# The inverse standard deviation of LayerNorm: ten VectorE steps against a Ln and an Exp on ScalarE

### What is the reference?

```python
def _layernorm(x, axis=-1, eps=1e-5):
    m = jnp.mean(x, axis=axis, keepdims=True)
    v = jnp.var(x, axis=axis, keepdims=True)
    return (x - m) / jnp.sqrt(v + eps)
...
# x: (16, 2048, 1024) float32
x = x + _layernorm(_L0_attn_ref(_layernorm(x, axis=-1), w_q, w_k, w_v, w_u, b_u), axis=-1)
x = x + _layernorm(_L0_ffn_ref(_layernorm(x, axis=-1), ...), axis=-1)
```

### What does the change do?

In the tiles of the first normalization (`emit_ln_tile_bf`), in the two of the up-projection and in B1, the inverse standard deviation is computed on ScalarE as exp(-0.5 ln(var + eps)). VectorE keeps the statistics and the negated mean. The 32 normalizations of the final stage keep the steps on VectorE. `emit_small_ln` is a function that the kernel already had.

```diff
@@ emit_ln_tile_bf
-    emit_rsqrt_dve(P, B, par4)
+    P.op("vector", lambda v: v.tensor_scalar(nm[:], mv[:, 0:1], -1.0, None,
+                                             ALU.mult), inc="ve")
+    P.wait("scalar", "ve")
+    P.op("scalar", lambda sc: sc.activation(rs[:], mv[:, 1:2], AF.Ln,
+                                            bias=B["eps"][:, 0:1]), inc="se")
+    P.wait("scalar", "se")
+    P.op("scalar", lambda sc: sc.activation(rs[:], rs[:], AF.Exp, scale=-0.5),
+         inc="ve_rs")
     if pend is not None:
         pend()
     P.wait("gpsimd", "ve_rs")
@@ the up-projection, in emit_attention
-                nm, rs = emit_small_ln_dve(P, B, st,
-                                           lambda po=po: PA[:, po:po + 1024])
+                nm, rs = emit_small_ln(P, B, st,
+                                       lambda po=po: PA[:, po:po + 1024])
@@ B1, in emit_ffn
-            nm, rs = emit_small_ln_dve(P, B, par, lambda: B["x1"][:])
+            nm, rs = emit_small_ln(P, B, par, lambda: B["x1"][:])
             if pend is not None:
                 pend()
```

### What did one profiled run look like?

The page is one execution under the profiler, slowest core; times in us unless marked ns, Lnnn a source line. Parts: engine busy times, 40 slices in busy tenths (PEclk is TensorE's granted clock), DMA queues, the critical chain, the costliest instruction groups (busy, mean ns, idle before and its releaser), DMA issues.

```text
span 7227.6 us, 91317 instructions; the slowest of 8 cores (7214.7 to 7227.6 us)
## 1 busy us (share of the span) xinstructions
PE 4736.0 (66%) x31972; PEld 3002.7 (42%) x31972; DVE 2786.5 (39%) x8034; ACT 1267.1 (18%) x1898; POOL 488.2 (7%) x399
## 2 busy tenths in 40 slices
PE   3857667575858585766767584858573332799964
PEld 2534343434434343434344443434341111688831
DVE  4252524343342424252434334242422225333368
ACT  1212121203031221212120303121120001222211
POOL 3010101000010101010100001010100001000012
PEclk8868777686868686877768686868685555899986
DMA  4010101101010101010100101010101123100034
GB/s 99 1 56 2 54 20 37 36 21 48 9 56 1 56 1 56 1 56 15 41 31 26 48 9 56 1 56 1 56 1 67 70 77 128 46 13 16 10 120 160
DMA packets 95117, 299.53 MB, mean 41 GB/s; under 512 B 14800, under 2 KB 14800, under 8 KB 94672
## 3 DMA queue, kind: packets, MB, share of 16 engines
q1 hardware_dynamic: 90000, 285.30, 11.8%
q0 software_dynamic: 4672, 8.39, 0.8%
HBM read 268.49 MB, written 33.55 MB: 42 GB/s over the span
## 4 chain that ended last, share of the span: by engine, by line
PE 50%; DVE 24%; issue 10%; DMA 6%; ACT 6%; DVEq 2%; POOL 1%; SPq 1%; ACTq 0%; POOLq 0%
PE PA L438 13%; PE PB L455 12%; PE PB L770 5%; PE PB L516 5%; PE PB L759 4%; ACT ex L552 3%; PE PB L481 3%; PE PA L532 3%; DVE bnb L297 3%; PE PA L649 2%; DVE bnb L298 2%; DVE rs L252 2%; DVE rs L250 2%; DVE rs L254 2%; DVEq L65 2%
## 5 line engine op out<-in xcount | busy, mean ns | idle before, releaser
L552 ACT ACTIVATE ex<-PA 128x1024 bf16<-128x1024 f32 (+15 forms) x1024 | 624.8, 624 | 2684.7 <-PE PA L542 2647.6
L438 PE MATMUL PA<-lnf,wk_sb 128*128 128x512 bf16 x4096 | 920.6, 389 | 36.2 <-ACT of L328 36.2
L455 PE MATMUL PB<-wv_sb,lnf 128*128 128x512 bf16 x4096 | 886.7, 379 | 0.0
L438 PEld LDWEIGHTS PA<-lnf,wk_sb 128*128 128x128 bf16 x4096 | 407.6, 100 | 547.6 <-issue 87.8
L516 PE MATMUL PB<-ex,va 128*65 128x256 bf16 (+15 forms) x4096 | 485.0, 243 | 203.4 <-ACT ex L552 123.8
L445 DVE CAST kf<-PA 128x512 bf16<-128x512 f32 x512 | 354.0, 691 | 673.7 <-PE PA L438 673.7
L455 PEld LDWEIGHTS PB<-wv_sb,lnf 128*128 128x128 bf16 x4096 | 400.8, 98 | 483.3
L463 DVE CAST va<-PB 128x1024 bf16<-128x1024 f32 x256 | 314.1, 1227 | 578.6 <-PE PB L455 578.6
L532 PE MATMUL PA<-qf,kf 128*128 128x256 bf16 (+15 forms) x4096 | 513.2, 255 | 22.1 <-DVE qf L492 22.1
L317 PE MATMUL PA<-identf,lt 128*128 128x128 f32 x640 | 154.3, 421 | 568.9 <-POOL lt L308 489.7
L577 DVE CAST rb<-PB 64x1024 bf16<-64x1024 f32 x64 | 77.9, 1217 | 1163.1 <-PE PB L570 1163.1
(11 more groups left out here) (107 smaller groups left out, 5705.8 us busy)
## 6 DMA issues: line engine op xcount, KB each, us to landing
xt<-xg SPq DMA_DIRECT2D x128, 512.0 KB, 3.7
xt<-xm SPq DMA_DIRECT2D x96, 512.0 KB, 4.8
ex<-xg SPq DMA_DIRECT2D x64, 512.0 KB, 3.6
of<-xg SPq DMA_DIRECT2D x64, 512.0 KB, 3.6
va<-alns SPq DMA_DIRECT2D x64, 256.0 KB, 5.3
va<-ln2s SPq DMA_DIRECT2D x32, 512.0 KB, 3.7
alns<-ex SPq DMA_DIRECT2D x32, 256.0 KB, 2.0
ln2s<-va SPq DMA_DIRECT2D x16, 512.0 KB, 3.0
```

Source lines behind the costliest of these rows:

```text
L438: P.op("tensor", lambda t, dmc=dmc, hp=hp, g4=g4, po=po: t.matmul(PA[:, po:po + 512], wk[:, 1024 * dmc + 128 * hp: 1024 * dmc + 128 * (hp ...
L455: P.op("tensor", lambda t, dmc=dmc, kt=kt, hf=hf, po=po: t.matmul(PB[:, po + 512 * hf: po + 512 * (hf + 1)], lnf[:, 2048 * dmc + 128 * kt: ...
L552: P.op("scalar", lambda s, vs=vs, slot=slot, idx=idx: s.activation(sub3(ex, 1024 * (idx % 2) + vs, [256, 4], [1, 256 - vs]), sub3(PA, slot ...
```

### How long did it take before?

| what | value |
|---|---|
| time, median of 2 runs | 7291.35 us (7232.65 to 7350.04) |
| the profiled execution's own time | 7229.22 us |
| its span, slowest of 8 cores | 7227.6 us |
| mean granted TensorE clock | 0.747 to 0.749 of full speed |
| busy: PE / VectorE / ScalarE / GpSimd | 66% / 39% / 18% / 7% |
| load of one 512 KB tile, from issue to landing, median | 3.7 us |
| normalization of the second batch (18 tiles) | 390.7 to 484.9 us, 94.2 us |
| its keys, values; its attention and up-projection | 113.4 us; about 130 us |

### Did it help?

Faster: a run takes 8.7% less time than it did.

The changed kernel took 6599.8 us (median of four runs, 6596.9 to 6613.7) beside 7227.7 to 7236.5 us before (median of eight runs 7233): a ratio of 0.913, 95% interval 0.9114 to 0.9146, some 633 us less.

The account below looks back on a forecast made before the run. VectorE's chain of tiny steps was taken to pace the first normalization at 4.55 us a tile; 34 + 4 + 3.5, about 41 us in 16 batches, 660 us off 7232, left about 6575; predicted 6580 us, 6480 to 6760.

Parts of the forecast that it names:

- 34 us a batch from a pace of 2.4 us a tile: First normalization: VectorE's 4.55 us a tile falls to 2.4 us, winning 16 x 2.15 = 34 us a batch.
- four engines' or queues' own times near 2 us: First normalization, per tile: VectorE about 1.9 us, ScalarE 1.01 + 0.6 us and two handshakes, TensorE 1.94, loads 1.9.
- the loop through a load buffer: First normalization: landing 3.7 us, then statistics, scalar steps and application, about 8 us in all, over four buffers.
- 4 us for the last two tiles: End of each batch's normalization: the last two tiles, whose loads are less hidden, win some 4 us.
- 3.5 us for the up-projection: Up-projection of each batch: its two tiles win 3.5 us.
- The same in all 16 batches: All batches: about 41 us won in each of 16, 660 us together.
- Nothing in B1: B1: no gain counted; ScalarE's copy, and the store and loads behind it, wait for the Exp.
- Loads that allow only 3.2 us a tile: First normalization: loads on all cores at once allow only 3.2 us a tile, about 6790 us; no chance given.
- A table load before each Ln and Exp: ScalarE: 2 x 1.28 us more a tile, about 4.5 us, longer up-projection, about 7290 us; given little chance.

### Why was the prediction right, and where its reasons were not?

The main cause is VectorE's own time per tile in the first normalization. The chain of tiny steps took 2.85 of its 4.55 us a tile and paced the whole stage, while ScalarE had room (busy 18 of the stage's 94 us). With the Ln and Exp on ScalarE the normalization of the second batch, from the issue of its first load to the end of its last copy, went from 94.1 us (390.67 to 484.72) to 57.7 us (367.13 to 424.78). Changing this normalization alone gave 566 of the 633 us (6667 us beside 7233). That it is the occupancy and not an earlier result shows in the run in which ScalarE's result came early and VectorE made the old steps for nothing: 5.26 us a tile, 7317 us, slower than before.

The forecast of 6580 us (6480 to 6760) against 6600 measured adds up 34, 4 and 3.5 us, about 41 us in each of 16 batches, from these terms:

- *34 us a batch from a pace of 2.4 us a tile.* The size holds: in the third batch GpSimd's applications of the 16 tiles come 36.21/15 = 2.41 us apart, where they came 69.25/15 = 4.62 us apart, 33 us less. The first and the sixteenth, before:

```profile
737.98 1.20 POOL L308 TENSOR_SCALAR lt<-xt,nm,rs 128x1024 f32<-128x1024 f32 x1 [257.49 <-DVE rs L257]
...
807.23 1.20 POOL L308 TENSOR_SCALAR x_<-of,nm,rs 128x1024 f32<-128x1024 f32 x1 [3.36 <-DVE rs L257]
```

  and after:

```profile
672.42 1.20 POOL L315 TENSOR_SCALAR lt<-xt,nm,rs 128x1024 f32<-128x1024 f32 x1 [251.86 <-ACT rs L309]
...
708.63 1.20 POOL L315 TENSOR_SCALAR x_<-of,nm,rs 128x1024 f32<-128x1024 f32 x1 [1.40 <-ACT rs L309]
```

- *What sets 2.4 us.* The prediction named four engines' or queues' own times near 2 us and the loop through a load buffer (landing, statistics, Ln, Exp and application, shared by four buffers). The loads did hold VectorE up for 0.4 to 1.4 us before many tiles, but they did not set the pace alone: eight buffers in place of four took nearly all of those waits away and won nothing (6614 us). The prediction missed a ring in ScalarE's program order. The copy of a tile takes the count that it waits for when it is put in the program, one tile late, so the copy of tile k waits for the transposes of tile k+1; behind it in ScalarE's program stands the Exp of tile k+3, and GpSimd's application of tile k+3 waits for that. So tile k+3 cannot be applied before tile k+1 has been transposed, two tiles a turn. The changed kernel's timeline, third batch, shows it:

```profile
703.41 1.20 POOL L315 TENSOR_SCALAR x_<-xt,nm,rs 128x1024 f32<-128x1024 f32 x1 [1.41 <-ACT rs L309]
...
704.87 1.94 PE L324 MATMUL PA<-identf,x_ 128*128 128x128 f32 x8 [0.66 <-POOL x_ L315]
...
706.90 1.01 ACT L335 CAST lnf<-PA 128x1024 bf16<-128x1024 f32 x1 [1.10 <-PE PA L324]
...
707.81 0.30 ACT L306 ACTIVATE rs<-mv,eps 128x1 f32<-128x1 f32 x1
708.20 0.20 ACT L309 ACTIVATE rs<-rs 128x1 f32<-128x1 f32 x1
...
708.63 1.20 POOL L315 TENSOR_SCALAR x_<-of,nm,rs 128x1024 f32<-128x1024 f32 x1 [1.40 <-ACT rs L309]
```

  The copy starts at 706.90, when the transposes begun at 704.87 end, and the ring closes after 708.63 - 703.41 = 5.22 us for two tiles, 2.6 us a tile. The mean of 2.41 us is lower, since the first tiles of a batch run ahead and some transposes took less than the 1.94 us of this row, at a higher granted clock; so the clock's rise in the stage is worth at most some 0.2 of the 2.2 us that a tile became shorter (an estimate from these rows). The same wait stood in the kernel before; there no Exp stood behind it and the pace was VectorE's 4.55 us. With the copy waiting for its own transposes the kernel took 6532 us, with eight buffers as well 6455 us. So ring and buffers, 2.6 and some 2.2 us a tile, both lie above VectorE's 1.88 us, and each hides part of what taking away the other would bring. The 2.4 us was chosen as a margin above limits near 2 us, without the ring; that the number was met is partly luck.
- *4 us for the last two tiles, 3.5 us for the up-projection.* The two tiles normalized behind the up-projection, at the end of each batch, from the first statistics to the end of the second application, went from 12.28 us (714.15 to 726.43) to 8.10 us (653.82 to 661.92): 4.2 us a batch. The first normalization won 94.1 - 57.7 = 36.4 us, so 3.4 us besides the 33 us of the 16 tiles go to its last two.
- *The same in all 16 batches.* The first batch begins while the weights load, and from its first application to its last it went from 104.4 to 85.1 us, 19 us instead of 36. This is the term that was too large. The sum by the rows is 15 x (36.4 + 4.2) + 19 + 4.2 + 8 for B1 (next term), or 640 us against 633 measured; 8 us won in B1, which was counted at nothing, stand against some 17 us lost in the first batch.
- *Nothing in B1*, the stage after the batches that normalizes 32 tiles for the second layer, because ScalarE's copy of the tile before would wait for the Exp. Nearly right: B1 went from 258.3 to 250.7 us (its transposes, from first to last), a quarter of a microsecond for each of 32 tiles, though the chain after the mean is some 2 us shorter. On the timeline of the changed kernel that copy comes behind the Exp, and store and load behind the copy:

```profile
5757.25 0.15 DVE L217 TENSOR_SCALAR nm<-mv 128x1 f32<-128x1 f32 x1
5757.50 0.29 ACT L220 ACTIVATE rs<-mv,eps 128x1 f32<-128x1 f32 x1 [3.87 <-DVE nm L217]
5757.89 0.20 ACT L223 ACTIVATE rs<-rs 128x1 f32<-128x1 f32 x1
5758.02 1.01 ACT L725 CAST va<-PA 128x1024 bf16<-128x1024 f32 x1
...
5759.11 0.32 SPq L685 DMA_DIRECT2D ln2s<-va  x1
5759.52 0.39 SPq L694 DMA_DIRECT2D xt<-xm  x1
```

  The copy's transposes had ended at 5756.3 us, 1.7 us before it began. In the kernel before, the copy followed its transposes at once:

```profile
6081.04 1.94 PE L710 MATMUL PA<-identf,lt 128*128 128x128 f32 x8 [7.61 <-POOL lt L703]
...
6083.13 1.01 ACT L718 CAST va<-PA 128x1024 bf16<-128x1024 f32 x1 [8.54 <-PE PA L710]
...
6084.21 0.32 SPq L678 DMA_DIRECT2D ln2s<-va  x1
```

  The order was not changed in a run of its own, so this reading of B1 rests on the two traces.
- *Loads that allow only 3.2 us a tile*, put at about 6790 us; the prediction's own terms, 16 x 1.35 + 4 + 3.5 us in 16 batches, give some 6770 us. It did not come: with eight buffers and the copy's wait corrected a load came every 1.88 us.
- *A table load before each Ln and Exp*, the way to the other side, did not happen: there are two loads of 1.28 us in the whole kernel, as before.

### What carries over to other kernels?

Look first at which engine's own time repeats at the pace of a stage; short steps that depend on each other cost it their full latency, here 0.26 us for 0.16 us of work, and another engine with room can take them. Then read the program order of the engine that receives the work: a wait that was harmless there, a copy that waits one tile too long, becomes the new limit once something urgent stands behind it. When two limits lie close together, removing one alone tells little: eight load buffers brought nothing by themselves and 77 us once the wait was right (6532 to 6455 us).

### What did the runs show of the hardware that was not expected?

Eight transposes took 1.94 us at the granted clock of 0.50 (1.2 GHz) that the first normalization had before, and 1.06 us where it was 1.00 (2.4 GHz). The stage's mean granted clock was 0.50 before, with eight transposes every 4.6 us, 0.59 in the changed kernel, every 2.4 us, and 0.75 (352.5 to 400.0 us) with the copy's wait corrected and eight load buffers, every 1.9 us. So TensorE's 1.94 us a tile was no floor, and the kernel with both corrections went below it.

In the run in which VectorE also made the old steps for nothing, one of them on 128x1 columns had a median of 642 ns instead of 159 ns. The Trainium skill (GPSIMD Engine Reference, "1. Specifications") says that GpSimd shares its interfaces to the on-chip memory with VectorE and that instructions of VectorE with two such inputs contend. The trace agrees: in batches 2 to 16 GpSimd made 270 applications, and in each of them one VectorE step with two inputs began 0.2 us or more after GpSimd's start; all 270 lasted until GpSimd's end, to within 0.02 us. The 240 that began within 0.04 us of GpSimd's start took 0.16 us, and the step with one input between the two kinds never took more. So even a step on 128x1 columns waited for the rest of GpSimd's instruction:

```profile
427.08 1.19 POOL L345 TENSOR_SCALAR x_<-xt,nm,rs 128x1024 f32<-128x1024 f32 x1 [4.07 <-ACT rs L338]
427.11 0.16 DVE L300 TENSOR_TENSOR rx<-rx,sq 128x1 f32<-128x1 f32 x1
427.38 0.15 DVE L302 TENSOR_SCALAR rx<-rx 128x1 f32<-128x1 f32 x1
427.64 0.64 DVE L305 TENSOR_TENSOR sq<-sq,rx 128x1 f32<-128x1 f32 x1
```
